# Capacity experts on their kept tokens alone: positions found, rows fetched and added by indirect transfers

### Which function is being tuned?

```python
N = B * T
xf = x.reshape(N, D)
probs = jax.nn.softmax(xf @ gate_w.T, axis=-1)
scores_sel = _xmoe_route(probs)      # 0 where a token isn't routed to the expert, or not among its 456
h = jax.nn.gelu(jnp.einsum('nd,efd->enf', xf, w1), approximate=False)
y_e = jnp.einsum('enf,edf->end', h, w2)
y = jnp.einsum('ne,end->nd', scores_sel, y_e)
...
h = h + _L3_ffn_ref(_layernorm(h, axis=-1), L3_ffn_gate_w, L3_ffn_w1, L3_ffn_w2)
```

### Which lines change?

The tokens are gathered as rows (`rows=True`): no features of all tokens are kept. While the routing runs, the queue of SyncE copies the normalized rows to an array in DRAM, the residual to the output, and all weights of the experts to SBUF. When the shares are masked, they are appended to the DRAM rows (8 numbers to each), and the routing goes on: from the mask, it computes which token takes each of an expert's 456 places, by prefix sums, two comparisons with counts, and 32 matmuls with one-hot columns. `capacity_blocks` then handles each expert's 456 places as 4 chunks of 114: four indirect transfers fetch the rows, they are turned, multiplied with plain float32 matmuls, passed through Gelu, multiplied again, scaled by the share, and added to the output in DRAM by four indirect transfers with an addition. Rows and results have two buffers each; the sending of an expert waits until that of the expert before has landed. `experts` and `store` are gone.

```diff
-def store(c, out):
...
-def experts(c, r, a, names, nf, func):
...
+CHUNKS = CAPACITY // T
+assert CAPACITY == CHUNKS * T == N
+ROW = D + E
...
+class Places:
+    def __init__(self, c, st, ph):
+        self.token = c.sb(st, ph + "_token", [P, E * CHUNKS], I32)
+        self.rows = c.nc.dram_tensor(ph + "_rows", (B * T, ROW), F32, kind="Internal").ap()
+        self.w1 = c.sb(st, ph + "_w1", [P, E, KD * D])
+        self.w2 = c.sb(st, ph + "_w2", [P, E, KD * D])
...
+def route_by_threshold(c, r, d, a, out):
...
+            @block.sync
+            def _(sp):
+                sp.dma_start(d.rows[:, 0:D].rearrange("(b t) f -> t b f", t=T), r.z[:T, :, :]).then_inc(moved, 16)
+                sp.dma_start(out.rearrange("b t f -> t b f"), c.resid[:T, :, :]).then_inc(moved, 16)
+                sp.dma_start(d.w1[:], a["xmoe_w1"].rearrange("e p k f -> p e (k f)")).then_inc(moved, 16)
+                sp.dma_start(d.w2[:], a["xmoe_w2"].rearrange("e p k f -> p e (k f)")).then_inc(moved, 16)
+                sp.wait_ge(moved, 64)
+                sp.wait_ge(share_ready, 1)
+                sp.dma_start(d.rows[:, D:ROW].rearrange("(b t) e -> t b e", t=T), r.share[:T]).then_inc(share_out, 16)
+                sp.wait_ge(share_out, 16)
...
+                pe.wait_ge(share_ready, 1)
+                kept = rank[:T].rearrange("p b e -> p e b")
+                pe.matmul(pc[:T, 1, :B * E], earlier[:T, :T], kept, start=True, stop=True)
+                pe.matmul(pc[:T, 2, :B * E], c.ones[:T, :T], kept, start=True, stop=True).then_inc(prefixed2, 1)
+
+                pe.wait_ge(spot_ready, 1)
+                for k in range(2):
+                    four = slice(4 * k, 4 * k + 4)
+                    pe.transpose(pc[:, 0, k * T:(k + 1) * T], spot[:T, four, :].rearrange("p e b -> p (e b)"),
+                                 c.ident[:T, :T])
+                    for n, table in enumerate((starts, ends)):
+                        at = 2 * T + 4 * k + 2 * n
+                        last = pe.matmul(pc[:, 0, at:at + 2], table[0:1, four, :].rearrange("p e b -> p (e b)"),
+                                         c.ones[0:1, 0:2], start=True, stop=True)
+                last.then_inc(turned, 1)
+                pe.wait_ge(hot_ready, 1)
+                for k in range(2):
+                    if k:
+                        pe.wait_ge(compared, k)
+                    for m in range(CHUNKS):
+                        for q in range(4):
+                            rows = slice(QUARTER * q, QUARTER * (q + 1))
+                            last = pe.matmul(pf[:T, q, m * T:(m + 1) * T], hot[rows, k, m * T:(m + 1) * T],
+                                             by_tile[rows, k, :], start=True, stop=True)
+                    last.then_inc(found, 1)
...
-                link.after(dve.tensor_tensor(r.share[:T], r.share[:T], rank[:T], ALU.mult))
+                dve.tensor_tensor(r.share[:T], r.share[:T], rank[:T], ALU.mult).then_inc(share_ready, 1)
...
+                dve.wait_ge(prefixed2, 1)
+                link.after(dve.tensor_copy(totals[:T], pc[:T, 2, :B * E].rearrange("p (e b) -> p e b", e=E)))
+                link.after(dve.tensor_tensor_scan(places[:T].rearrange("p e b -> p (e b)"),
+                                                  runs[:T].rearrange("p e b -> p (e b)"),
+                                                  totals[:T].rearrange("p e b -> p (e b)"), 0.0, ALU.mult, ALU.add))
...
+                reached_b = above[:T].rearrange("p b e f -> p (b e f)")[:, :E * CHUNKS * B].rearrange(
+                    "p (e m b) -> p e m b", e=E, m=CHUNKS)
+                wide = [T, E, CHUNKS, B]
+                link.after(dve.tensor_tensor(reached_b, ends[:T].unsqueeze(2).to_broadcast(wide),
+                                             slots[:T].unsqueeze(1).unsqueeze(3).to_broadcast(wide), ALU.is_le))
+                link.after(dve.tensor_reduce(tile_of[:T].rearrange("p (e m) -> p e m", e=E), reached_b, AX.X, ALU.add))
...
+                last.then_inc(hot_ready, 1)
+                for k in range(2):
+                    sixteen = slice(16 * k, 16 * k + 16)
+                    dve.wait_ge(found, k + 1)
+                    four = [T, 4, CHUNKS, T]
+                    dve.tensor_tensor(beyond[:T], pf[:T, :, :N].rearrange("p q (m t) -> p q m t", m=CHUNKS),
+                                      slots[:T].unsqueeze(1).unsqueeze(3).to_broadcast(four),
+                                      ALU.is_le).then_inc(compared, 1)
+                    dve.wait_ge(compared, k + 1)
+                    link.after(dve.tensor_reduce(in_tile[:T, sixteen].rearrange("p (q m) -> p q m", q=4), beyond[:T],
+                                                 AX.X, ALU.add))
+                    link.after(dve.scalar_tensor_tensor(token[:T, sixteen], tile_of[:T, sixteen], float(T),
+                                                        in_tile[:T, sixteen], ALU.mult, ALU.add))
+                    link.after(dve.tensor_copy(d.token[:T, sixteen], token[:T, sixteen]))
...
+def capacity_blocks(c, d, out):
+    nc = c.nc
+    with ExitStack() as st:
+        x = c.sb(st, "caps_x", [P, 2, CHUNKS, ROW])
+        xt = c.sb(st, "caps_xt", [P, KD, N])
+        inner = c.sb(st, "caps_inner", [P, KD, N])
+        y = c.sb(st, "caps_y", [P, 2, CHUNKS, D])
+        pt = c.banks(st, "caps_pt", KD)
+        ph = c.banks(st, "caps_ph", KD)
+        py = c.banks(st, "caps_py", 4)
+        (x_in0, x_in1, turned, xt_ready, inner_sum, inner_made, y_sum, y_ready, sent) = c.sems(
+            "x_in0 x_in1 turned xt_ready inner_sum inner_made y_sum y_ready sent", "caps")
+        x_in = (x_in0, x_in1)
+        rows_out = out.rearrange("b t f -> (b t) f")
+        w1 = d.w1[:].rearrange("p e (k f) -> p e k f", k=KD)
+        w2 = d.w2[:].rearrange("p e (k f) -> p e k f", k=KD)
+        def tokens_of(e, m):
+            return bass.IndirectOffsetOnAxis(ap=d.token[:T, CHUNKS * e + m:CHUNKS * e + m + 1], axis=0)
+        with nc.Block() as block:
+            @block.gpsimd
+            def _(pool):
+                def fetch(e):
+                    if e >= 2:
+                        pool.wait_ge(y_ready, e - 1)
+                    for m in range(CHUNKS):
+                        pool.indirect_dma_start(x[:T, e % 2, m, :], None, d.rows, tokens_of(e, m))\
+                            .then_inc(x_in[e % 2], 16)
+                def send(e):
+                    pool.wait_ge(y_ready, e + 1)
+                    if e:
+                        pool.wait_ge(sent, 16 * CHUNKS * e)
+                    for m in range(CHUNKS):
+                        pool.indirect_dma_start(rows_out, tokens_of(e, m), y[:T, e % 2, m, :], None,
+                                                compute_op=ALU.add).then_inc(sent, 16)
+                fetch(0)
+                fetch(1)
+                for e in range(E):
+                    send(e)
+                    if e + 2 < E:
+                        fetch(e + 2)
+                pool.wait_ge(sent, 16 * CHUNKS * E)
+            @block.tensor
+            def _(pe):
+                def turn(e):
+                    pe.wait_ge(x_in[e % 2], 16 * CHUNKS * (e // 2 + 1))
+                    if e:
+                        pe.wait_ge(xt_ready, e)
+                    for k in range(KD):
+                        for m in range(CHUNKS):
+                            last = pe.transpose(pt[:, k, m * T:(m + 1) * T], x[:T, e % 2, m, k * P:(k + 1) * P],
+                                                c.ident[:T, :T])
+                    last.then_inc(turned, 1)
+                def first(e):
+                    pe.wait_ge(xt_ready, e + 1)
+                    if e:
+                        pe.wait_ge(inner_made, e)
+                    for f in range(KD):
+                        for k in range(KD):
+                            last = pe.matmul(ph[:, f, :N], w1[:, e, k, f * P:(f + 1) * P], xt[:, k, :],
+                                             start=k == 0, stop=k == KD - 1)
+                    last.then_inc(inner_sum, 1)
+                def second(e):
+                    pe.wait_ge(inner_made, e + 1)
+                    if e >= 2:
+                        pe.wait_ge(y_ready, e - 1)
+                    for m in range(CHUNKS):
+                        for f in range(KD):
+                            last = pe.matmul(py[:T, 2 * (e % 2) + m // 2, m % 2 * D:(m % 2 + 1) * D],
+                                             inner[:, f, m * T:(m + 1) * T], w2[:, e, f, :],
+                                             start=f == 0, stop=f == KD - 1)
+                    last.then_inc(y_sum, 1)
+                turn(0)
+                first(0)
+                for e in range(E):
+                    if e + 1 < E:
+                        turn(e + 1)
+                    second(e)
+                    if e + 1 < E:
+                        first(e + 1)
+            @block.scalar
+            def _(act):
+                for e in range(E):
```

(114 more changed lines are left out.)

### Where does the old version spend its time?

One profiled execution on the slowest core, in us unless ns is written; L12 is line 12 of the kernel. 1 busy time (PEld: TensorE's weight loads), 2 busy tenths in 40 slices (PEclk: granted clock), 3 DMA queues, 4 the chain that ended last, 5 costly groups with the idle time before them and its releaser, 6 DMA issues. The chain is left out here.

```text
span 4070.8 us, 70687 instructions
## 1 busy us (share of the span) xinstructions
PE 3267.7 (80%) x27254; PEld 2520.8 (62%) x27254; DVE 2768.3 (68%) x5034; ACT 1742.5 (43%) x2418; POOL 696.9 (17%) x511
## 2 busy tenths in 40 slices
PE   6999998288839988995967989866778888627996
PEld 5777776288826766765754555544546666526996
DVE  5777774268747766675666787877778898774553
ACT  2766673044405544552003333326645555402442
POOL 0000000434451001101003545440011010011010
PEclk8999996589969999996988999988989999758998
DMA  2000000365420000000001000000000000000001
GB/s 83 1 1 1 1 1 1 105 210 200 166 59 2 2 2 10 2 2 21 0 0 42 1 1 0 0 0 0 0 12 2 1 2 2 1 0 26 10 5 37
DMA packets 47433, 103.11 MB, mean 25 GB/s; under 512 B 12853, under 2 KB 32036, under 8 KB 40740
## 3 DMA queue, kind: packets, MB, share of 16 engines
q1 hardware_dynamic: 39288, 86.46, 6.4%
q0 software_dynamic: 7904, 13.29, 1.1%
HBM read 80.68 MB, written 19.01 MB: 24 GB/s over the span
## 5 line engine op out<-in xcount | busy, mean ns | idle before, releaser
L2434 POOL TENSOR_TENSOR gla_taken<-gla_state,gla_qt 128x456 f32<-128x456 f32 x256 | 278.6, 1100 | 280.2 <-DVE gla_state L2665 191.0
L2665 DVE TENSOR_TENSOR_SCAN gla_state<-gla_at,gla_ps 128x460 f32<-128x460 f32 x256 | 267.9, 1095 | 32.3 <-DVE gla_rows L2621 8.0
L2502 PE MATMUL gla_po<-gla_taken,gla_place 128*128 128x456 f32 x512 | 242.5, 557 | 0.0
L2493 PEld LDWEIGHTS gla_ps<-ident,gla_wide 115*128 115x128 f32 x1024 | 116.6, 144 | 153.1 <-issue 84.4
L535 PE MATMUL rff_pa<-rff_cosines 128*114 128x114 f32 x1024 | 200.1, 278 | 5.2 <-ACT rff_cosines L607 5.2
L2083 PE MATMUL top_py<-top_w,top_zt 128*114 x768 | 180.2, 397 | 23.1 <-DVE top_w L2099 23.1
L1362 PE MATMUL xmoe_py<-xmoe_w,xmoe_inner 128*114 128x256 f32 x1536 | 192.5, 281 | 1.2 <-DVE xmoe_inner L1390 1.2
L601 ACT ACTIVATE rff_size<-rff_less,rff_br 128x912 f32<-128x912 f32 x128 | 134.4, 1050 | 137.2 <-DVE rff_less L690 136.5
L1362 PEld LDWEIGHTS xmoe_py<-xmoe_w,xmoe_inner 128*114 128x114 f32 x1536 | 189.2, 176 | 4.9 <-issue 1.2
L535 PE MATMUL rff_pa<-rff_sines 128*114 128x114 f32 x1024 | 190.8, 269 | 0.0
L1390 DVE TENSOR_TENSOR xmoe_inner<-xmoe_inner 128x912 fp32r<-128x912 f32 x64 | 70.9, 1108 | 175.5 <-ACT xmoe_inner L1380 175.5
(11 more groups left out here) (595 smaller groups left out, 8553.9 us busy)
## 6 DMA issues: line engine op xcount, KB each, us to landing
blocks_w<-in_top_w SPq DMA_DIRECT2D x44, 1024.0 KB, 6.6
top_xd<-first_zero SPq DMA_DIRECT2D x1, 5632.0 KB, 18.4
blocks_x<-top_xd SPq DMA_DIRECT2D x22, 256.0 KB, 4.2
top_yd<-blocks_y POOLq DMA_DIRECT2D x22, 256.0 KB, 4.2
xmoe_w<-in_xmoe_w SPq DMA_DIRECT2D x16, 256.0 KB, 2.8
out<-resid SPq DMA_DIRECT2D x1, 3648.0 KB
patches<-in_patches SPq DMA_DIRECT2D x8, 444.0 KB, 6.7
blocks_b<-in_top_b SPq DMA_DIRECT2D x22, 128.0 KB, 3.5
```

What stands on the lines that cost most here:

```text
L2434: pool.tensor_tensor(taken[:, w % 4], state[:, w % 4, :, 1:], qt[:, q, w // DH], ALU.mult).then_inc(taken_ready, 1)
L2493: last = pe.transpose(ps[:, w % 4, j * L:(j + 1) * L], wide[:L, w % 4, j, :], c.ident[:L, :L])
L2502: pe.matmul(po[:, m, :N], place[:, e, :], taken[:, w % 4].rearrange("p j t -> p (j t)"), start=e == 0, stop=e == DH - 1).then_inc(o_sum, 1)
L2665: dve.tensor_tensor_scan(state[:, w % 4].rearrange("p j t -> p (j t)"), at[:, q, w // DH].rearrange("p j t -> p (j t)"), ps[:, w % 4, :G * ...
```

### How long did it take before?

| what | us |
| --- | --- |
| time, median of 3 (lowest to highest) | 4071.9 (4063.74 to 4072.82) |
| the profiled execution's own time | 4072.45 |
| its span | 4070.8 |
| TensorE matmuls busy, whole span | 3267.7 (80%) |
| VectorE busy, whole span | 2768.3 (68%) |
| stretch 3587 to 3697 us (routing): TensorE / VectorE busy | 9.45 / 84.18 |
| stretch 3697 to 4043 us (experts): TensorE / VectorE / ScalarE busy | 342.05 / 174.72 / 140.82 |
| stretch 4043 to 4071 us (store): TensorE busy; transfers | 0.00; 134 GB/s |

### Did it help?

The kernel now needs 3.6% less time.

The changed kernel takes 3922.68 us (median of 4 runs, 3920.15 to 3930.42) against 4072.05 us (median of 4, 4063.74 to 4072.82): 149 us less, ratio 0.9641, 95% interval 0.9622 to 0.9660. The forecast was 3940 us, 3900 to 3995.

The account below looks back on a forecast made before the run. TensorE was taken to bound the old experts' stretch, busy 342 of 346 us. Some 383 us replaced, less 33 for finding places and 218 for the experts, saves 132 us: 3940 us, 3900 to 3995 eight times in ten.

Parts of the forecast that it names:

- replaced: from the mask to the end, before: Old experts' stretch and store: 351 us from weights' split to store's issue, 28 more for the store; some 383 us replaced.
- the finding of the places, to the first fetch: After the mask: about 25 dependent VectorE steps, large ones 2 us or a little more, and TensorE steps; 33 us.
- filling, to the first scaling: Start of the new experts' part, before the six rounds: filling takes 31 us.
- six rounds of the loop: New experts' part: a loop through memory sets the pace, 27 us per expert, six times: 162 us.
- the last expert's products: End of the new experts' part, after the six rounds: the last expert's products take 14 us.
- saved: Whole kernel: 383 us replaced, less 33 and 218 us for the new parts, saves 132 us.
- A send: After an expert's scaling: four sends take 5.7 us, about 1.4 us each, priced from earlier indirect fetches.
- The second product: In each expert's round, after the turning: 16 records of 256 columns on TensorE, 7 to 10 us.
- The turning: In each round, after the fetched rows land: TensorE turns them before the next second product, 3.3 us.
- The tail: End of the kernel: the last expert's scaling, sending and landing take 11 us.
- strongest way to a slower kernel: Sends adding in DRAM take 5 us apiece, not 1.4; each expert over 41 us, kernel about 4085 us; slower 0.03.

### Why was the prediction right, and which of its terms were not?

The main cause of the outcome: before the change, each of 8 experts was applied to all 8 groups of 456 tokens, 64 products of an expert with a group at 5.3 us, which filled TensorE (342 us busy in 346). The change leaves one group of kept tokens per expert, and TensorE's matmuls in the experts' part fall to 77 us. That is 9.7 us a group, more than the 5.3 us before, so the saving comes from the number of groups and not from cheaper products. That the time before went with the groups was shown by applying the old kernel's experts to half of them, the other half's output left out: 171 us less, half of the stretch. The final store, 28 us at the end of the kernel, went under the routing as well. Of the 384.2 us from the mask on the shares to the end, 231.1 are left.

What remains is far above an eighth of the 351 us that the experts took before, because the new part is not paced by TensorE. It is paced by a loop: results scaled, four sends, four fetches for the expert after next, their landing, the turning, the next second product. The forecast said so, 27 us a round; six rounds took 152.9 us, 25.5 each. With the fetches issued ahead of the sends into a third buffer of rows, and nothing else changed, the kernel took 3859.69 us, and a round fell to 14.4 us, GpSimd's own issue time. With each expert's first product computed twice, 3.2 us more TensorE work in each round, the six rounds took 153.3 us. Both were foretold from the loop, and both speak against TensorE as what sets the pace.

The terms, as forecast and as traced:

| term | forecast, us | measured, us |
| --- | --- | --- |
| replaced: from the mask to the end, before | 383 | 384.2 |
| the finding of the places, to the first fetch | 33 | 27.0 |
| filling, to the first scaling | 31 | 21.9 |
| six rounds of the loop | 162 | 152.9 |
| the last expert's products | 14 | 7.8 |
| its scaling, sending and landing, to the end | 11 | 21.5 |
| saved | 132 | 153.1 |

- The finding of each place's token was put at 33 us from about 25 steps; VectorE's large steps did cost 2.06 us each as forecast, and most of the small ones 0.4 us. The estimate was 6 us too generous.
- A send was priced as a fetch, 1.4 us. It took 2.14 (1.83 busy and 0.30 of issue), so four took 8.6 us and not 5.7. This step failed, and the reason is the addition: with plain writes in its place a send took 1.42 us and the kernel 3894.69 us. The Trainium skill's page "DMA: Bandwidth & Descriptors", section "Anatomy of one DMA — SWDGE (gpsimd) path", calls the generation of descriptors "small, variable" and puts most of a transfer's fixed cost into its completion. The landing here fits the second point (a fetch of 114 rows lands 2.6 us after its instruction ends, 3.7 - 1.13), though no row splits these 2.6 us into moving and completion. On the first point the trace differs, if GpSimd's time for the instruction is that generation, which no row shows, and the sum has to go by the trace. GpSimd's 1.43 and 2.14 us per transfer make up 14.3 us of a round, and alone they set the pace once the loop is cut.
- The second product was put at 7 to 10 us, the upper end being its 16 records at 0.634 us apiece, a figure read in the routing, at the granted clock 0.50, from a matmul of two records with nothing behind it. In a row of 16 they overlap: 3.7 us at the full clock of 2.4 GHz (0.23 us a record), 4.3 to 5.8 in the loop, 5.1 on average, where the granted clock starts at 0.50 of that.
- The turning was put at 3.3 us; it takes 1.8, and the second product starts 1.6 us after it began. The 3.3 us are 16 records of the gather, which the forecast took for one expert's turning; the account of the rows ahead of it counts a float32 transpose as two records. It stands as one: the 64 transposes of the gather (32 tiles, two each) left 64 records in the trace, and an expert's 8 left 8. So the term was the price of two turnings.
- In a round these errors nearly cancel. The forecast's 27 us have 11 for the turning and the second product, where the trace has 6.7 (1.6 + 5.1), and 2.9 us too little for the sends. So the round came out only 1.5 us off. The same too high prices bear on the filling and on the last expert's products, where a second product took 3.7 us; the forecast gives no sum for these two, so it stays open how their errors of 9.1 and 6.2 us divide.
- The tail was put at 11 us, for scaling, four sends and landing. It took 21.5, and this step failed as well: the order of the sends was left out. In the kernel an expert's additions wait until those of the expert before have landed, and the last expert was ready only 7.8 us after the one before. In the timeline of the changed kernel, the last scaling, the first and the last of its sends:

```profile
3907.30 1.66 DVE L2383 TENSOR_SCALAR caps_y<-caps_py,caps_x 114x256 f32<-114x256 f32 x4 [6.13 <-PE caps_py L2345]
...
3914.06 1.83 POOL L2306 DMA_INDIRECT out<-caps_y,xmoe_token  x1 [4.29 <-DMA out<-caps_y,xmoe_token]
...
3920.46 1.82 POOL L2306 DMA_INDIRECT out<-caps_y,xmoe_token  x1 [0.31 <-issue]
```

  The scaling ends at 3908.96, and the sends begin at 3914.06, after a wait of 4.29 us for landing: about 5 of the 10.5 us. The rest is the sends' own price, their landing 5.3 us after issue and not 3.7, and some 3 us from the last landing (3920.46 + 5.3) to the end of the span, for which the forecast had no term. The Trainium skill's page "DMA: Bandwidth & Descriptors", section "Rules for kernel authors", says why such a wait has to stand: an accumulating transfer reads its destination and writes it later, and another write to these bytes in between is lost. No run here shows that loss.

The forecast's strongest way to a slower kernel, sends of 5 us apiece, did not come: the addition cost 0.71 us, not 3.6. Its price of about 4085 us does not come out of the forecast's own terms either; 3.6 us more for each of 32 sends are 115 us, and 3940 + 115 is 4055. The forecast was right in the mechanism of the loop. It came out 17 us too high (21 by the traces, 132 against 153.1 saved) because the too high prices of the turning, the second product, the filling and the finding outweighed the too low ones of the sends and the tail; that it came so near is luck in part.

### What carries over to other kernels?

When work is cut by picking rows, forecast the new stage from its loop of dependences and not from the work that is left: here 77 us of matmuls took 204 us, and the order of two calls on one engine, with one more buffer, was worth 63 us (3922.68 to 3859.69; 67.7 in the traces, from the mask on). How much of it the order brings by itself was not run. An estimate from the parts of a round (2.0 to the first issue, 8.0 for four fetches and their landing, 1.6 of turning, 5.1 of second product) is 16.7 us a round with two buffers, where 25.5 and 14.4 were measured. Prefetches that do not depend on a result belong ahead of the stores that do. Price an indirect transfer by its issuing engine too, and one that adds by a row of its own.

### What did the runs show of the hardware that was not expected?

- An indirect transfer of 114 rows of about 1 KB took GpSimd 1.13 us as a fetch, 1.12 us as a plain write, and 1.83 us as a write with addition; from issue to landing 3.7, 3.4 and 5.3 us.
- TensorE's clock in the loop: granted 0.50 (1.2 GHz) by the end of its wait for rows and through the turning, 1.00 (2.4 GHz) in the next first product. The same first product takes 5.83 us in the filling, where the clock reads 0.50 until 3740 us, near its end, and 3.22 us in the loop. Stretches of one round of the changed kernel:

```profile
3774.30:3776.50 2.20, 0.02 (x1) 0.00 (x0) 0.00 (x0) 0.93 (x1) 1.90 (x2) 1.00 0.20 14
...
3784.00:3789.80 5.80, 0.00 (x0) 0.00 (x0) 0.00 (x0) 0.00 (x0) 2.77 (x3) 0.50 0.33 84
3789.80:3791.70 1.90, 1.81 (x9) 1.81 (x10) 0.00 (x0) 0.00 (x0) 0.00 (x0) 0.50 0.00 0
3791.70:3794.00 2.30, 2.30 (x6) 1.66 (x6) 1.11 (x1) 0.00 (x0) 0.00 (x0) 0.50 0.00 0
3797.00:3800.30 3.30, 3.22 (x9) 1.33 (x7) 1.66 (x4) 0.05 (x1) 1.14 (x1) 1.00 0.00 0
```

  The rows are the start and the end of the wait, the turning, the start of the second product, and the next expert's first product. The clock (third column from the right) starts the wait at 1.00 and ends it at 0.50, with TensorE idle in between; it is still at 0.50 in the turning and at the start of the second product, and at 1.00 in the next first product.
